# Moving the first radial layer of a graph network from the tensor-product stage into the attention stage, with its result kept in DRAM

## What was changed

The relu units are made in the attention stage. Per chunk, in two pieces of 1728 columns, ScalarE makes the units into PSUM and their fp16 copy, VectorE subtracts that copy from the units, and the sync engine stores both halves in a DRAM tensor. The scale that the halves need is worked out at the start of this stage. The tensor product drops the weight loads, units, copies and splits, and loads each pack with two DMAs from DRAM, already stacked. A few semaphores of the stages around are folded into others.

```diff
+PIECE = T * P // 4
 # attention
+        w_row = [sb(f"w_row{q}", [P, PIECE]) for q in range(2)]
+        high = [sb(f"high{q}", [P, PIECE], FP16) for q in range(2)]
+        low = [sb(f"low{q}", [P, PIECE], FP16) for q in range(2)]
+        units = psD[:, 0:PIECE]
...
+                def load_w(q, chunk):
+                    for h in range(2):
+                        sp.dma_start(w_row[q][h * HID:(h + 1) * HID, :],
+                                     a["wT"][bass.ds(chunk * (T * P) + (2 * q + h) * PIECE, PIECE)].rearrange("(o n) -> o n", o=1).to_broadcast([HID, PIECE])
+                                     ).then_inc(w_here[q], 16)
+                def store_units(q, chunk):
+                    for h in range(2):
+                        frm, to = slice(h * HID, (h + 1) * HID), slice((2 * q + h) * PIECE, (2 * q + h + 1) * PIECE)
+                        sp.dma_start(a["hid"][bass.ds(chunk * P, HID), to], high[q][frm, :]).then_inc(hid_stored[q], 16)
+                        sp.dma_start(a["hid"][bass.ds(chunk * P + HID, HID), to], low[q][frm, :]).then_inc(hid_stored[q], 16)
...
+                        for q in range(2):
+                            sp.wait_ge(split_done, i * 4 + b * 2 + q + 2)
+                            store_units(q, i * 2 + b)
+                            if not (last and b == 1):
+                                load_w(q, i * 2 + (b + 1))
                         sp.wait_ge(frame_stored[b], i * 16 + 16)
...
                         act.wait_ge(spread_ready, c1 * 3)
                         act.sem_inc(q_free, 1)
+                        for q in range(2):
+                            act.wait_ge(w_here[q], i * 64 + b * 32 + 32)
+                            act.wait_ge(split_done, i * 4 + b * 2 + q + 1)
+                            nc.scalar.activation(units, w_row[q][:, :], ACT.Relu, bias=b1[:, :], scale=w1[:, :]).then_inc(units_ready, 1)
+                            act.wait_ge(units_ready, i * 4 + b * 2 + q + 1)
+                            act.wait_ge(hid_stored[q], i * 128 + b * 64 + 64)
+                            nc.scalar.activation(high[q][:, :], units, ACT.Copy).then_inc(high_ready, 1)
...
                         step(v.tensor_copy(qseed[:, :, 0], qrun[:, :, T]))
+                        for q in range(2):
+                            vec.wait_ge(high_ready, i * 4 + b * 2 + q + 1)
+                            vec.wait_ge(hid_stored[q], i * 128 + b * 64 + 64)
+                            v.tensor_tensor(low[q][:, :], units, high[q][:, :], ALU.subtract).then_inc(split_done, 1)
                         vec.wait_ge(kv_here[b], i * (16 * T) + 16 * T)
 # tensor product
-                def load_w(r, at):
...
-                def stack_up(r, q, first=False):
-                    sp.wait_ge(split_done, q + 3)
-                    sp.sem_inc(parts_seen, 1)
+                def stack_up(r, pack, chunk, h, first=False):
                     if not first:
-                        sp.wait_ge(radial_ready, (q - 1) * GPP)
-                    for half in range(2):
-                        frm, to = slice(half * HID, (half + 1) * HID), slice(half * HALF, (half + 1) * HALF)
-                        sp.dma_start(stack[0:HID, r, to], high[r][frm, :]).then_inc(stacked[r], 16)
-                        sp.dma_start(stack[HID:P, r, to], low[r][frm, :]).then_inc(stacked[r], 16)
-                        sp.dma_start(capped[0:HID, r, to], high[r][frm, :]).then_inc(stacked[r], 16)
+                        sp.wait_ge(radial_ready, (pack - 1) * GPP)
+                    cols = slice(h * 2 * HALF, (h + 1) * 2 * HALF)
+                    sp.dma_start(stack[:, r, :], a["hid"][bass.ds(chunk * P, P), cols]).then_inc(stacked[r], 16)
+                    sp.dma_start(capped[0:HID, r, :], a["hid"][bass.ds(chunk * P, HID), cols]).then_inc(stacked[r], 16)
...
-                def hidden(i, pack):
-                    r, q, use = pack % 2, i * (2 * PACKS) + pack, i * PACKS + pack // 2
-                    act.wait_ge(w_here[r], use * 32 + 32)
-                    nc.scalar.activation(units[r][:, :], units[r][:, :], ACT.Relu, bias=b1[:, :], scale=w1[:, :]).then_inc(units_ready, 1)
-                    act.wait_ge(units_ready, q + 1)
-                    act.wait_ge(stacked[r], use * 96 + 96)
-                    nc.scalar.activation(high[r][:, :], units[r][:, :], ACT.Copy).then_inc(high_ready, 1)
...
-                def split(i, pack):
-                    r, q = pack % 2, i * (2 * PACKS) + pack
-                    vec.wait_ge(high_ready, q + 1)
-                    v.tensor_tensor(low[r][:, :], units[r][:, :], high[r][:, :], ALU.subtract).then_inc(split_done, 1)
...
                                 for n in ahead.get(s, ()):
                                     components(step, 1 - b, c + 1, n)
-                            if s % 3 == 2 and not (last and b == 1):
-                                split(i, (b + 1) * PACKS + s // 3)
                             fold(b, c, s)
 # DRAM
+    a["hid"] = nc.dram_tensor("scratch_hid", (CHUNKS * P, T * P), FP16, kind="Internal").ap()
```

More of the change, by code:

```diff
@@ L134, in pairs_apart, with power_of_two @@
     body(PAIRS - 1, False, True)
+def power_of_two(v, step, x):
+    step(v.tensor_scalar(x, x, 1.0e-12, None, ALU.max))
+    step(v.tensor_scalar(x.bitcast(I32), x.bitcast(I32), 0x7F800000, None, ALU.bitwise_and))
 def build_identity(pool, step, ident):
@@ L200, in prologue @@
         x_loaded, w_loaded, samp_loaded = sem("x_loaded"), sem("w_loaded"), sem("samp_loaded")
-        wblk_cleared, zeros_set, q_filled = sem("wblk_cleared"), sem("zeros_set"), sem("q_filled")
+        q_filled = sem("q_filled")
         pool_done, vec_done, act_done = sem("pool_done"), sem("vec_done"), sem("act_done")
@@ L218, in _ @@
                 sp.dma_start(xs[:, :, :], a["x"].rearrange("(p b) c -> p b c", b=BLOCKS)).then_inc(x_loaded, 16)
-                sp.wait_ge(wblk_cleared, 1)
+                sp.wait_ge(pool_done, 2)
                 for j in range(GROUP):
@@ L280, in _ @@
                 step = chain(act, act_done)
-                act.wait_ge(zeros_set, 1)
+                act.wait_ge(pool_done, 1)
                 rows = a["qexp"][0:EDGES_PAD, :].rearrange("(p s) c -> p (s c)", s=SLOTS)
@@ L427, in attention @@
         zrow = sb("zrow", [2, STATE])
+        w1, b1, scale = sb("w1", [P, 1]), sb("b1", [P, 1]), sb("scale", [P, 1])
+        w_all, tops, scale0, ones_row = sb("w_all", [P, SLOTS]), sb("tops", [P, 3]), sb("scale0", [1, 1]), sb("ones_row", [1, P])
+        w_row = [sb(f"w_row{q}", [P, PIECE]) for q in range(2)]
+        high = [sb(f"high{q}", [P, PIECE], FP16) for q in range(2)]
+        low = [sb(f"low{q}", [P, PIECE], FP16) for q in range(2)]
+        units = psD[:, 0:PIECE]
         src_loaded, dst_loaded, attr_loaded, q_loaded, kv_here, stored = (
@@ L435, in attention @@
         frame_ready, frame_free = sem("frame_ready"), sem("frame_free")
+        w_here, hid_stored = ([sem(f"{n}{q}") for q in range(2)] for n in ("w_here", "hid_stored"))
+        w_loaded, scale_steps, scale_back = (sem(n) for n in ("w_loaded2", "scale_steps", "scale_back"))
+        units_ready, high_ready, split_done = sem("units_ready"), sem("high_ready"), sem("split_done")
         frame_stored = [sem(f"frame_stored{b}") for b in range(2)]
@@ L448, in load_src @@
                     sp.dma_start(src_i[b][:, :], edges("src")[:, bass.ds(at, T)]).then_inc(src_loaded[b], 16)
+                def load_w(q, chunk):
[8 more added lines that the diff above has]
+                        sp.dma_start(a["hid"][bass.ds(chunk * P + HID, HID), to], low[q][frm, :]).then_inc(hid_stored[q], 16)
                 load_src(0, 0)
                 load_src(1, T)
+                sp.dma_start(w_all[:, :], a["wT"].rearrange("(p s) -> p s", s=SLOTS)).then_inc(w_loaded, 16)
+                for half in (slice(0, HID), slice(HID, P)):
+                    sp.dma_start(w1[half, :], a["w1"]).then_inc(w_loaded, 16)
+                    sp.dma_start(b1[half, :], a["b1"]).then_inc(w_loaded, 16)
+                load_w(0, 0)
+                load_w(1, 0)
                 def body(i, last):
@@ L473, in _ @@
                 pairs(sp, body)
+                for q in range(2):
+                    sp.wait_ge(hid_stored[q], 64 * (CHUNKS + 1))
             @block.gpsimd
@@ L485, in _ @@
                                 bass.IndirectOffsetOnAxis(ap=src_i[b][:, t:t + 1].bitcast(U32), axis=0)).then_inc(kv_here[b], 16)
+            @block.tensor
+            def _(pe):
+                pe.wait_ge(scale_steps, 1)
+                for j in range(3):
+                    turn = nc.tensor.matmul(psD[0:1, j * P:(j + 1) * P], tops[:, j:j + 1], k["ident"][:, :], start=True, stop=True)
+                turn.then_inc(scale_back, 1)
+                pe.wait_ge(scale_steps, 2)
+                nc.tensor.matmul(psD[:, 512:513], ones_row[:, :], scale0[:, :], start=True, stop=True).then_inc(scale_back, 1)
             @block.scalar
@@ L493, in _ @@
```

(115 more changed lines are left out.)

5 lines of the change are left out of this document (removed).

## The program it belongs to

```python
# layer 0, h = relu(layernorm(x))
q, k, v = h @ Wq, h @ Wk, h @ Wv
scores = einsum('ehd,ehd->eh', q[dst], k[src]) * inv_sqrt_d
e = exp(scores - segment_max(scores, dst)[dst])
x = x + (segment_sum(e * v[src], dst) / segment_sum(e, dst)) @ Wo
# layer 1, h = relu(layernorm(x))
R = relu(edge_weight[:, None] @ w1 + b1) @ w2 + b2     # w1: 1 x 64
Y = spherical_harmonics(edge_attr_3)
msg = blocks of einsum('euv,ef,evi,ofi->euo', R, Y, h[src], C)
x = x + segment_sum(msg, dst)
```

## The kernel as it stood

| | |
|---|---|
| time, median of 3 runs | 9208.38 us (9191.51 to 9210.93) |
| the profiled execution | 9176.9 us, span 9175.1 us |
| GpSimd (POOL) busy | 6926.4 us, 75% |
| VectorE (DVE) busy | 5008.3 us, 55% |
| TensorE (PE) busy | 3812.2 us, 42% |
| ScalarE (ACT) busy | 1961.5 us, 21% |
| mean DMA rate | 75 GB/s |

### Profiler output for the unedited kernel

The page is one execution under the profiler, slowest core; times in us unless marked ns, Lnnn a source line. Parts: engine busy times, 40 slices in busy tenths (PEclk is TensorE's granted clock), DMA queues, the critical chain, the costliest instruction groups (busy, mean ns, idle before and its releaser), DMA issues. The chain is left out here.

```text
span 9175.1 us, 70106 instructions
## 1 busy us (share of the span) xinstructions
PE 3812.2 (42%) x20406; PEld 2991.3 (33%) x20406; DVE 5008.3 (55%) x4743; ACT 1961.5 (21%) x1940; POOL 6926.4 (75%) x6677
## 2 busy tenths in 40 slices
PE   1000000000000000000388888888888888888883
PEld 0000000000000000000266666666666666666662
DVE  3133333333333333332477777777777777777773
ACT  0021221212212112121122222222222222222220
POOL 6777777777777777776777777777777777777774
PEclk6555555555555555555699999999999999999996
DMA  7122222222222222221233333333333333333331
GB/s 284 39 65 57 62 63 60 65 57 62 63 58 67 57 62 63 58 66 38 65 84 83 80 84 81 84 84 84 80 82 85 85 84 82 80 84 84 83 79 29
DMA packets 416998, 691.52 MB, mean 75 GB/s; under 512 B 170350, under 2 KB 247902, under 8 KB 405070
## 3 DMA queue, kind: packets, MB, share of 16 engines
q1 hardware_dynamic: 174376, 356.79, 14.4%
q0 software_dynamic: 213216, 166.16, 11.1%
q10 hardware_dynamic: 29382, 168.33, 4.5%
HBM read 345.81 MB, written 190.98 MB: 59 GB/s over the span
## 5 line engine op out<-in xcount | busy, mean ns | idle before, releaser
L909 POOL DMA_INDIRECT feat<-scratch_h,src x3132 | 3557.5, 1136 | 973.1 <-issue 954.2
L483 POOL DMA_INDIRECT kv<-scratch_kv,src_i x3132 | 2961.8, 946 | 968.0 <-issue 954.2
L935 PE MATMUL psS<-prod,ident 128*128 128x192 f32 x11136 | 1895.0, 326 | 0.0
L1181 DVE TENSOR_TENSOR prod<-psR,ops 128x1536 f32<-128x1536 f32 x1044 | 1784.6, 1752 | 148.4 <-PE psR L925 138.4
L935 PEld LDWEIGHTS psS<-prod,ident 128*128 128x128 f32 x11136 | 1838.6, 190 | 75.1 <-DVE prod L1181 0.3
L700 PE MATMUL psA<-ident,tail 128*36 128x128 f32 x3 | 0.8, 413 | 4098.9 <-DVEq L725 4098.9
L700 PEld LDWEIGHTS psA<-ident,tail 128*36 128x36 f32 x3 | 0.3, 128 | 4099.5 <-DVEq L725 4099.5
L924 PE MATMUL psR<-whigh,stack 128*128 128x512 f16 x3132 | 1227.9, 392 | 54.0 <-DVE prod L1181 36.3
L925 PE MATMUL psR<-wlow,capped 128*128 128x512 f16 x3132 | 1221.2, 390 | 0.0
L589 DVE TENSOR_TENSOR qk<-psQ,kv 128x1728 f32<-128x1728 f32 x58 | 113.5, 1957 | 2017.8 <-DMA kv<-scratch_kv,src_i 2017.8
L1027 ACT ACTIVATE red<-psS,scales 128x192 f32<-128x192 f32 x522 | 219.4, 420 | 3350.0 <-PE psS L938 3350.0
(11 more groups left out here) (250 smaller groups left out, 3863.8 us busy)
## 6 DMA issues: line engine op xcount, KB each, us to landing
units<-in_wT SPq DMA_DIRECT2D x348, 288.0 KB, 4.6
scratch_state<-out ACTq DMA_DIRECT2D x58, 1080.0 KB
scratch_qexp<-zeros ACTq DMA_DIRECT2D x32, 1566.0 KB, 43.9
kv<-scratch_kv,src_i POOLq DMA_INDIRECT x3132
qin<-scratch_qexp SPq DMA_DIRECT2D x58, 864.0 KB, 4.6
feat<-scratch_h,src POOLq DMA_INDIRECT x3132
stack<-high SPq DMA_DIRECT2D x348, 144.0 KB
stack<-low SPq DMA_DIRECT2D x348, 144.0 KB
```

What stands on the lines that cost most here:

```text
L483: nc.gpsimd.indirect_dma_start(kv[b][:, t, :], None, a["kv"], bass.IndirectOffsetOnAxis(ap=src_i[b][:, t:t + 1].bitcast(U32), axis=0)).the ...
L909: nc.gpsimd.indirect_dma_start(feat[b][:, t, :], None, a["h2"], bass.IndirectOffsetOnAxis(ap=src_i[b][:, t:t + 1].bitcast(U32), axis=0)).t ...
L935: nc.tensor.matmul(psS[:, r, 0:GC].rearrange("p (x u) -> p x u", u=VU), ident[:, :], prod[r][:, :, j, :], start=(n == 0), stop=False)
L1181: v.tensor_tensor(prod[r][:, half * TRI * KINDS:(half + 1) * TRI * KINDS, :, :], psR[:, g % 2, :, :].rearrange("p t (x j u) -> p (t x) j u ...
```

## Forecast, written ahead of the run

The prediction took GpSimd's back-to-back indirect gathers to bound both edge stages. It summed 9 us for the splits and 24 us for other alignments to some 33 us off 9208, predicting 9175 us, range 9110 to 9216.

## Measured

The edit saved 1.1% of the run time.

The changed kernel took 9096.06 us (median of 4 runs, 9093.33 to 9101.54) where the kernel before took 9205.09 us (9191.51 to 9210.93): a ratio of 0.9887 (95% interval 0.9873 to 0.9900), which is some 104 us less; the two medians alone differ by 109. The profiled executions lie a little closer together, at spans of 9096.2 and 9175.1 us, and it is these 79 us that the traces can account for.

The account below looks back on a forecast made before the run.

Parts of the forecast that it names:

- the forecast 33: Whole kernel: the predicted gain in us, 9 for the tensor product's splits plus 24 for other alignments, off 9208 us.
- GpSimd's gathers bound both edge stages: Tensor product and attention: GpSimd issues gathers one after another, 3557.5 and 2961.8 us busy; ScalarE, TensorE, stacked-operand loads are off the path.
- A gather issued while VectorE works on two inputs in SBUF is held: Tensor product: such a gather took 2.64 us, ending 0.79 us after the product; the 1.35 us split is such an instruction.
- The split always stands behind another such instruction: Tensor product, three splits per chunk: a gather issued during the split loses only 0.05 us, 9 us over 174.
- The allowance of a tenth of the 235 us ceiling: Tensor product: other alignments of split and gather must cost more; 24 us allowed as an estimate.
- the 235 us ceiling: Tensor product: the most that removing 174 splits of 1.35 us could give back.
- The new splits in the attention cost nothing: Attention, two splits per chunk: they read PSUM, and gathers beside such a product stay at 0.94 us, so nothing is added.
- strongest way to the other side: Attention: the new split, about 2 us twice per chunk, holds gathers half its length, 116 us, about 9290 us; slower 0.07.

## Review

### Why the prediction was wrong

The time went the forecast way, by 104 us and not by the forecast 33, and landed at 9096 us, below the range of 9110 to 9216. The main cause of the gain is that VectorE's splits, with both inputs in SBUF, no longer stand beside the tensor product's gathers: with the three splits per chunk alone left out of the kernel before, and every DMA and all ScalarE work kept, it ran at 0.9900 of its time (interval 0.9883 to 0.9916), against 0.9887 (0.9873 to 0.9900) for the whole change.

- **GpSimd's gathers bound both edge stages, and what does not change a gather's time does not move the end.** Right. In the profiled executions the gathers of the tensor product lost 79.9 us (3557.5 to 3477.6) and the span 78.9. Six stacking DMAs per pack, the weight loads and ScalarE's units were worth nothing that could be measured beside that.
- **A gather issued while VectorE works on two inputs in SBUF is held, and the split is such an instruction.** Right. An instruction of the same 1.35 us with one input, put in the third split's place of the changed kernel, left it at 0.9877 of the time before; the split there, with two inputs, made it 0.9931. The two differ in operation and output as well, but the attention's split with one input moved from PSUM to SBUF, which changes neither, held the gathers too (last point). The Trainium skill, page "SBUF — State Buffer", section "SBUF: two separate sides", says that VectorE with two SBUF inputs and a GpSimd operation that reads SBUF exclude each other, and that the one that starts first "gets the pair for the whole instruction". The traces agree that the gather waits, and differ on where the wait ends, as the next point shows. A wait of VectorE behind a gather that began first is not seen: the last component step took 1.50 us beside a gather begun 0.1 us ahead of it, and 1.51 us in the other chunks.
- **The split always stands behind another such instruction, so it costs the gather 0.05 us, 9 us over 174 splits.** This is the step that failed. It took one of a chunk's three places for all of them. In the place that was read, and in the one like it, the gather is let go at the end of the instruction before the split, and the next one is issued 1.2 us into the split, with some 0.15 us of it left. The hold there was 49.9 and 22.9 us in all with the split and 59.9 and 22.5 without: worth nothing directly, as predicted. In the third place the split stands between the last component step and the fold, two additions with both inputs in SBUF. There a gather caught in the component step was not let go at that step's end: it was held through the split and the fold to a length of 3.88 us, in 47 of 56 chunks. That stretch alone took 140.3 us from the gathers, and 61.7 after the change, which is nearly all of the 79.9 us between the two traces.
- **The allowance of a tenth of the 235 us ceiling, 24 us, for other alignments.** Mis-sized, and it had no row behind it. Together with the 9 us the forecast was 14% of the ceiling; 104 us is 44% of it. In the traces, 47 held gathers shorter by 3.88 - 2.61 = 1.27 us are 60 us. A chunk of the changed kernel in which the gather is held past the last component step loses some 2.6 us at its last two component steps, and another some 0.7, so 13 fewer such chunks (34, not 47) are some 25 us more.
- **The new splits in the attention cost nothing, since they read PSUM.** Right, and it mattered: the gathers there went from 2961.8 to 2965.2 us. With both inputs of that split in SBUF the kernel ran at 1.0108 of the time before, and the attention's gathers took 173 us more than in the changed kernel. The forecast's strongest way to the other side, that the new split holds the gathers after all, had put this at 116 us.

What stays open: how the gain divides among the three splits. Put back alone into the changed kernel, the third split took some 40 us of the gain back and the other two together some 35, each uncertain by some 20, though these two cost nothing where they stand. Open too is what decides whether the third place holds a gather in a chunk. In the traces it goes with the phase: where an instruction with two inputs in SBUF follows the last component step, a gather issued 0.36 to 0.43 us after that step began stays held into it, and one issued 1.14 to 1.17 us after is let go at the step's end. Which of the two comes goes with the gather caught one step earlier: where that one was let go at its step's end the late issue followed, and where it was held through the next fold the early one. What decides that is open. Chunks with the early gather, of 56, were 46 to 48 in the three traces of kernels with the first two splits and 34, 38, 39, 40 and 45 in the five of kernels without, so the first two may act by shifting the phase, but single traces do not show that. Nor is it known why a gather is let go between some instructions (a component product and the split) and not between others (the last component step and the split, or the fold).

### What to carry to other kernels

Where GpSimd's gathers set the pace, count every VectorE instruction with two inputs in SBUF against them, and look at each place where it stands: in this kernel two or three in a row could hold one gather to the end of the last. The instructions tried here with one input in PSUM, or with a single input, cost the gathers nothing. When a mechanism is read from the timeline, add it up over all places of a chunk before it is multiplied.

### What was not expected of the hardware

A gather caught by VectorE can stay held across two more instructions: 3.88 us, 0.81 us past the end of the third, in all 47 chunks of the kernel before in which it was issued 0.36 to 0.41 us into the first. With one instruction of 0.29 us with a single input between the first and the second, the gather was let go at the first one's end in all 46 such chunks (1.94 us), and the kernel before became quicker by 0.3%, with work added.

The hold comes in two lengths and not in a spread: 3.88 us (47 chunks) or 1.17 us (9 chunks) in the same place of the kernel before, depending on how the gather one step earlier came out.
